# Where in TensorE's order two of the five value blocks of an attention batch stand

### Which function is being tuned?

```python
scores = jnp.einsum('bhqd,bhkd->bhqk', Q, K) / jnp.sqrt(jnp.float32(d_k))
scores = jnp.where(causal[None, None], scores, -jnp.inf)
attn = jax.nn.softmax(scores, axis=-1)
out = jnp.einsum('bhqk,bhkd->bhqd', attn, V)
...
x = x + ga * _L0_attn_ref(h, ...)      # 16 batch elements, causal attention
h = _layernorm(x, axis=-1) * (1 + cb) + sb
x = x + gb * _L0_ffn_ref(h, ...)       # routed and shared experts
```

### What does the change do?

Two entries of TensorE's plan get another time. `values.0` and `values.1` leave their place after `max.1'` and stand directly ahead of `values.2`. In the sorted order the stretch becomes: `exp.8, exp.9, m_turn', max.0', max.1', max.2', exp.10, max.3', exp.11, max.4', x_turn, max.5', values.0, values.1, values.2, values.3, max.6', exp.0, exp.1, values.4`. The four together are 16 products, which the trace shows as 32 matmuls. All operations, sizes, waits and the orders of the other engines stay.

```diff
-        exp.5 55.34, exp.6 57.25, exp.7 58.03, exp.8 59.69, exp.9 59.79, values.0 60.45, values.1 60.45,
+        exp.5 55.34, exp.6 57.25, exp.7 58.03, exp.8 59.69, exp.9 59.79, values.0 64.69, values.1 64.70,
         exp.10 61.11, exp.11 63.13, values.2 64.71, values.3 64.72, values.4 66.30, o_turn 70.12,
```

### What did one profiled run look like?

The page is one execution under the profiler, slowest core; times in us unless marked ns, Lnnn a source line. Parts: engine busy times, 40 slices in busy tenths (PEclk is TensorE's granted clock), DMA queues, the critical chain, the costliest instruction groups (busy, mean ns, idle before and its releaser), DMA issues.

```text
span 481.6 us, 9195 instructions
## 1 busy us (share of the span) xinstructions
PE 454.9 (94%) x3028; PEld 313.8 (65%) x3058; DVE 343.1 (71%) x805; ACT 259.5 (54%) x489; POOL 353.3 (73%) x393
## 2 busy tenths in 40 slices
PE   3498999999999999999999899999999999999996
PEld 3454677666776677766667577666666666666673
DVE  4668988889988988888878646556565656565432
ACT  7452777776777777777777653323333232323231
POOL 4742888887988778887678988686868686868353
PEclk9999999999999999999999999999999999999999
DMA  6568334333533323433330040405050505050501
GB/s 196 160 148 207 92 122 125 106 109 96 149 121 106 114 78 124 125 104 102 93 99 19 5 176 0 176 1 197 0 200 0 199 1 199 1 197 1 197 1 44
DMA packets 37111, 50.45 MB, mean 105 GB/s; under 512 B 5192, under 2 KB 29800, under 8 KB 36040
## 3 DMA queue, kind: packets, MB, share of 16 engines
q1 hardware_dynamic: 35608, 47.37, 31.1%
q10 hardware_dynamic: 1456, 2.49, 1.8%
HBM read 38.30 MB, written 10.63 MB: 102 GB/s over the span
## 4 chain that ended last, share of the span: by engine, by line
PE 86%; DVE 6%; POOL 2%; DMA 2%; SPq 2%; issue 2%; ACT 1%; ACTq 0%; DVEq 0%
PE ps_b L1234 14%; PE ps_o L1145 10%; PE ps_s L1091 10%; PE ps_s L1038 8%; PE ps_s L1040 8%; PE ps_s L1039 8%; PE ps_s L1125 5%; PE ps_s L1089 5%; PE ps_s L1129 3%; DVE mx L857 2%; PE ps_t L1158 1%; PE ps_t L1173 1%; PE ps_t L1102 1%; PE ps_a L1189 1%; POOL ex L557 1%
## 5 line engine op out<-in xcount | busy, mean ns | idle before, releaser
L857 DVE TENSOR_REDUCE mx<-ps_s 128x2 f32<-128x512 f32 (+1 forms) x192 | 125.9, 683 | 25.7 <-PE ps_s L1091 23.8
L668 ACT ACTIVATE probs<-ps_s 128x512 f32<-128x512 f32 x192 | 108.5, 594 | 43.6 <-PE ps_s L1125 25.8
L576 POOL TENSOR_TENSOR v_ones<-v_ones,k_apart 128x512 f32<-128x512 f32 x64 | 84.6, 1326 | 46.6 <-DVE v_ones L993 45.9
L735 ACT ACTIVATE turned<-ps_s 128x512 f32<-128x512 f32 x80 | 47.9, 599 | 103.7 <-PE ps_s L1040 103.6
L993 DVE TENSOR_TENSOR v_ones<-turned,ps_s 128x512 f32<-128x512 f32 x80 | 54.7, 683 | 63.6 <-PE ps_s L1040 47.3
L1091 PE MATMUL ps_s<-k_apart,q_all 96*128 96x512 f32 x192 | 95.3, 515 | 0.9 <-DVE mx L857 0.5
L534 POOL TENSOR_SCALAR_AFFINE_SELECT probs<-probs 128x512 f32<-128x512 f32 (+1 forms) x96 | 75.4, 797 | 25.6 <-ACT probs L668 24.9
L1234 PE MATMUL ps_b<-v_ones,wd_sb 128*128 128x512 f32 x160 | 76.5, 592 | 0.0
L487 POOL TENSOR_SCALAR q_late<-q_all,own 104x512 fp32r<-104x512 f32 x32 | 50.5, 1589 | 4.8 <-DMA q_all<-mT 4.8
L1145 PE MATMUL ps_o<-probs,v_ones 128*32 128x128 f32 (+1 forms) x1024 | 51.6, 330 | 1.4 <-POOL probs L534 1.4
L1089 PE MATMUL ps_s<-mask_q,ident_b 128*128 128x256 bf16 (+1 forms) x162 | 49.3, 304 | 1.4 <-DVE mx L857 0.6
(11 more groups left out here) (171 smaller groups left out, 847.0 us busy)
## 6 DMA issues: line engine op xcount, KB each, us to landing
k_apart<-comb_rows SPq DMA_DIRECT2D x8, 2048.0 KB, 7.3
qk_rows<-hilo SPq DMA_DIRECT2D x32, 256.0 KB, 2.3
k_apart<-qk_rows SPq DMA_DIRECT2D x188, 32.0 KB
q_all<-qk_rows SPq DMA_DIRECT2D x45, 128.0 KB, 2.8
k_late<-qk_rows SPq DMA_DIRECT2D x48, 64.0 KB, 2.1
out<-x_all SPq DMA_DIRECT2D x8, 256.0 KB, 2.3
wmod_sb<-in_wgu ACTq DMA_DIRECT2D x5, 256.0 KB, 3.4
q_all<-mT SPq DMA_DIRECT2D x64, 8.0 KB
```

The lines of the kernel that those rows point to most:

```text
L576: g.tensor_tensor(h, h, w.rearrange("i (t e p) -> i e t p", t=T, e=E)[:, k - NSH], ALU.mult).then_inc(hid_weighed, 1)
L668: s.activation(probs[u][:, 512 * half:512 * half + 512], ps_s[2 + r % 2][:, :], ACT.Exp, scale=SCALE).then_inc(exp_done, 1)
L857: v.reduce_max(mx[:, 1 if heads == 2 else 0, NG * a + head:NG * a + head + heads], ps_s[r % 2][:, :].rearrange("p (g q) -> p g q", g=heads ...
```

### What were the times without the change?

| what | value |
|---|---|
| time, median of 3 | 485.07 us (483.35 to 486.59) |
| the profiled execution: its time, its span | 483.38 us, 481.6 us |
| TensorE busy, and its share of the chain that ended last | 94%, 86% |
| VectorE busy, ScalarE busy, GpSimd busy | 71%, 54%, 73% |
| value products (L1145), busy | 51.6 us, 10% of the chain |
| granted TensorE clock, mean | 0.998 |

### What was predicted before the run?

TensorE was taken to set the pace of the attention stage. About 0.8 us more per period over 15 periods is 12 us, some absorbed in the first elements, leaving 11 us: 485.07 + 11 is 496 us, range 488 to 502.

### Did it help?

Change in run time: +2.0%.

| what | before | after |
|---|---|---|
| time, median | 484.41 us (483.35 to 486.59, 4 runs) | 494.62 us (493.38 to 496.24, 4 runs) |
| ratio | | 1.0205, 95% interval 1.0164 to 1.0246 |
| span of the profiled execution | 481.6 us | 491.6 us |
| TensorE busy | 454.9 us | 454.7 us |
| TensorE's share of the chain that ended last | 86% | 77% |

What follows compares the result with a forecast made beforehand.

Steps and rivals of the forecast that it cites:

- max.2 cannot start sooner: Before max.2 on TensorE: VectorE, busy normalising until about 207.1 us, ends its first reduction near 207.8, so max.2 stays put.
- the wait at about 1 us: Ahead of max.2, with values.0 and values.1 gone from there, TensorE stands idle for about 1 us.
- the second half of the joined block: Value block behind max.5: four matmuls cost 0.24 us, so the second sixteen take about 0.96 us.
- a saved switch between value products and scores: One switch on TensorE goes away; of 0.41 us weight-path idle, mostly hidden, about 0.15 us is given back.
- the wait at the turn of the maxima: At m_turn: VectorE's next maxima come later with TensorE, so little of about 0.8 us per period is caught up.
- The case that it named against itself: The 0.42 us m_turn wait absorbs fully, the switch saves 0.41: 0.13 us a period lost, 487 us; within 1%, chance 0.16.
- 15 elements: Attention stage: a loss of about 0.8 us in each of 15 periods, 12 us in all.
- a slow start: First elements: setup and loads delay TensorE and absorb some of the 12 us, leaving 11 us.
- VectorE's normalisation: Ahead of max.2: keeps VectorE busy until about 207.1 us, before the first of five reductions taking 3.39 us.

### Why was the prediction right?

The main cause of the outcome: in the old order the first two value stages, 1.07 us of TensorE per element, ran while TensorE would have waited for VectorE anyway. The third round of maxima, max.2, cannot start until VectorE has reduced the first, and it stands right behind them in TensorE's order. Taken away from there, they left that wait empty (14 waits of 0.42 to 1.05 us, 11.8 us in all), and in their new place, joined to the other two value stages, they made TensorE's queue 0.86 us longer per element. The kernel went from 484.41 to 494.62 us.

- The prediction said that max.2 cannot start sooner when the block ahead of it is gone. From the turn of the maxima (m_turn), which opens the stretch, to max.2 it took 2.13 us before and 2.16 us after. Cutting half of the block in the old place showed it again: 0.43 us of work went and 0.43 us of wait came, and the kernel fell only from 484.8 to 483.0 us.
- It put the wait at about 1 us. It is 0.92 to 1.05 us in nine elements, about 0.65 us in two and 0.42 us in three.
- It put the second half of the joined block at 0.96 us and gave back 0.15 us for a saved switch between value products and scores, 0.8 us net. The net is near what was measured, but neither term is, and the nearness is partly luck. The joined block took 1.93 us against 1.07 us, so its second half is 0.86 us and not 0.96. And the switch that goes away lay in the old place, inside the wait, where it cost nothing: the step from the value block to the next round grew by the whole 0.86 us, with nothing given back, and the whole element by 0.91 us (14.79 to 15.70 us). Joining saves something only against the unjoined order, with the block out of the gap but standing alone: there the element took 15.94 us, 0.24 us more, and the kernel 498.7 us.
- It said that VectorE's later work, and so the wait at the turn of the maxima, moves with TensorE and little is caught up there. The case that it named against itself, 487 us, needed that wait to take up 0.42 us an element. The waits for VectorE there went from 2.2 to 1.8 us in all, so little was caught up.
- It counted 15 elements at 0.8 us less 1 us for a slow start, 11 us. The traced series from the turn of the maxima ahead of the first value block to the last one (14 periods) grew by 10.9 us, from 207.5 to 218.4 us, and the medians by 10.2 us. But the count was one too high, as only 14 elements have a max.2 behind their value stages, and the reason given for the discount was off: the first of the 14 lost 0.82 us, like the others. The elements that lost little (about 0.35 us, at 71, 182 and 245 us) are those in which VectorE was early. And one element, at 118 us, lost more: it took 17.09 us where its counterpart before took 15.30 us, with the granted clock at 0.57 from 120 to 124 us. So the sum came out right by errors that offset each other.
- It took VectorE's normalisation as it stood, 1.62 us, and did not ask why it was so long. Alone it takes 0.66 us: it was held up by a subtraction that GpSimd ran at the same time. With that subtraction put behind the next mask, the changed kernel took 488.18 us and its wait at max.2 was 0.42 us in most elements, while the old order took 483.08 us, within the uncertainty of no change. The step between the two orders is then 5.1 us in place of 10.2 us. About half of what the change costs thus rests on this collision. (Of that half up to about 1 us is the lowered clock at 120 us, which the trace with the subtraction moved does not show.) The other half comes from the 0.42 us that TensorE still waits for the first reduction: an element of the new order takes 15.07 us there and one of the old order 14.75 us.

The long joined block is not what costs: the unjoined order was slower still. One result stays open. With all four value stages joined in the old place most elements are short (14.74 us), but the kernel took 489.4 us. In its one trace a longer DMA wait ahead of the first value block, lowered clocks outside the series, a longer wait for GpSimd at the end and two further collisions on VectorE account for it. Whether they follow from the order is not shown.

### What carries over to other kernels?

Before moving work away from a place, ask when the next instruction in that queue could start without it: if another engine releases it only when the work in front of it ends, that work is free as far as the wait reaches, and in a place without a wait it costs its length. The sign is a row right behind the busy block whose weight load was released by another engine (here "DVE mx L857"), even where the busy engine shows almost no idle time. And when a small operation takes several times its usual length, look at what ends with it on the other engines: that may be what makes the gap.

### What did the runs show of the hardware?

- VectorE's `tensor_scalar` from SBUF to SBUF waits for a GpSimd `tensor_tensor` that runs at the same time. The pair of normalisations took 1.62 to 1.66 us in most elements where it ran beside one, and 0.66 us apart; a negation of 184 ns took 1.21 us and ended within 0.05 us of GpSimd's addition. VectorE's reductions out of PSUM do not: six took 4.11 us, 0.69 us each, while GpSimd's 1.28 us subtraction ran. The Trainium skill, "SBUF — State Buffer", section "Who interferes with whom", says that `tensor_scalar` can take the port pair that VectorE shares with GpSimd when its operands meet the conditions, that the pair is locked for a whole instruction, and that a reduction never contends there on this chip. The times of these traces agree.
- A block of value products in column groups of 32 that stands alone among matmuls over the full width costs TensorE about 0.24 us more than one joined to another such block: the unjoined order took 15.94 us an element, the joined one 15.70 us.
- TensorE's granted clock can fall in the middle of the attention stage. In the changed kernel it was 0.57 from 120 to 124 us, near the lower of its two levels (1.2 and 2.4 GHz), behind waits of 0.99 us at m_turn and 1.00 us at max.2; the matmul at 120.41 us took 0.59 us where it takes 0.39. The unjoined order and the new order with half of the block cut away had the same two waits, 0.99 and 1.00 or 1.01 us, and fell to 0.59 and 0.50. The kernel before, the changed kernel with the subtraction moved and the order with all four stages joined in the old place had the first of these waits, 0.99 to 1.01 us, but no such wait at max.2, and kept 1.00 there.
